# Products of zeros between the full-precision products of the first three chunks

## What was changed

A tile of zeros, 64 x 128, is added and cleared by VectorE at the start. In chunks 0, 1 and 2 a matmul of zeros by zeros is put behind every, every second and every fourth float32 product. Both operands are zero: `mapsT`, of which the columns 0 to 79 are the stationary operand here, is cleared at the start too and filled only in stage 2. The result goes to a PSUM bank that nobody reads at that time. It is 128 columns wide. `CT` is 2, `TILES` 10, `WINDOW` 32, `W2` 80 and `P` 128.

```diff
+EASED = 3
...
+        zeros = sb("zeros", [2 * WINDOW, P])
...
+            dve.memset(zeros[:], 0.0).then_inc(reset, 1)
...
-            dve.wait_ge(reset, 8)
+            dve.wait_ge(reset, 9)
...
+            def ease(count):
+                for n in range(count):
+                    pe.matmul(weight_bank[0:W2, 0:P], mapsT[:, 0:W2], zeros[:], start=True, stop=True)
...
                             last = pe.matmul(chunk_bank[s % 2][t][:, 0:width], expo[s % EXPOS][:, r, cols],
                                              rows[s % SLOTS][:, r, 0:width], start=(r == 0), stop=(r == TILES - 1))
+                            if s < EASED and (r, t) != (TILES - 1, CT - 1) and (CT * r + t) % 2 ** s == 0:
+                                ease(1)
...
-            pe.wait_ge(reset, 8)
+            pe.wait_ge(reset, 9)
```

## What the kernel has to compute

```python
v = x.reshape(B, C, N)                        # 4 x 256 x 25600
key_sm = softmax(v, axis=1)
q_sm = softmax(v, axis=2)
vq = einsum('bcn,bdn->bcd', v, q_sm)
out = einsum('bcn,bcd->bnd', key_sm, vq)
y = einsum('bchw,oc->bohw', gamma * out.reshape(x.shape) + x, conv_w) + conv_b
# layer 1: Haar transform of y, 1x1 convolution, batch norm, relu, 7x7 spatial gate,
# channel gate, 1x1 convolution to 4C, batch norm, relu, inverse Haar transform, + y
```

## Where the time went without the edit

| | before |
|---|---|
| time, median of 3 runs | 751.03 us (748.61 to 766.8) |
| time of the profiled execution | 750.66 us |
| its span, first to last instruction, slowest core | 748.9 us |
| spans of the 8 cores | 718.6 to 748.9 us |
| TensorE busy on the slowest core | 701.8 us (94%) |
| VectorE, ScalarE, GpSimd busy | 537.1, 397.0, 409.2 us |
| chain that ended last | 77% TensorE |
| float32 products of stage 1 (L1324) in that chain | 15% of the span |

### One profiled run, no edit

The page is one execution under the profiler, slowest core; times in us unless marked ns, Lnnn a source line. Parts: engine busy times, 40 slices in busy tenths (PEclk is TensorE's granted clock), DMA queues, the critical chain, the costliest instruction groups (busy, mean ns, idle before and its releaser), DMA issues.

```text
span 748.9 us, 12094 instructions; the slowest of 8 cores (718.6 to 748.9 us)
## 1 busy us (share of the span) xinstructions
PE 701.8 (94%) x4647; PEld 664.6 (89%) x4647; DVE 537.1 (72%) x921; ACT 397.0 (53%) x558; POOL 409.2 (55%) x170
## 2 busy tenths in 40 slices
PE   0999999999999899999999799999999999889995
PEld 0788888888888899999999799999998999779995
DVE  5897687697997747475656658476757756578997
ACT  3454464454555455555555457455664553476663
POOL 1765776767895545455555425353555551016776
PEclk9988888888999999999999999999999999989998
DMA  8944424334262474545351743537451610597954
GB/s 229 277 140 141 131 80 141 105 108 140 71 207 87 129 260 152 186 146 203 126 206 60 239 148 141 211 113 273 142 186 31 242 71 1 162 352 234 348 231 185
DMA packets 70200, 124.27 MB, mean 166 GB/s; under 512 B 2736, under 2 KB 60736, under 8 KB 66816
## 3 DMA queue, kind: packets, MB, share of 16 engines
q1 hardware_dynamic: 70144, 123.51, 50.0%
HBM read 97.26 MB, written 26.23 MB: 165 GB/s over the span
## 4 chain that ended last, share of the span: by engine, by line
PE 77%; DVE 12%; DMA 6%; issue 2%; ACT 1%; POOL 1%; SPq 0%; DVEq 0%; ACTq 0%
PE psum L1415 48%; PE psum L1324 15%; PE psum L1329 6%; DMA load_ring<-in_x_keys 4%; PE psum L1468 2%; PE psum L1299 1%; DVE load_ring L714 1%; PE psum L1355 1%; PE psum L1281 1%; DMA more_rows<-in_x_rows 1%; DVE psum L637 1%; DMA sig_all<-sig_scratch 1%; DVE key_max L665 1%; POOL key_lo L998 1%; DVE maps L791 1%
## 5 line engine op out<-in xcount | busy, mean ns | idle before, releaser
L998 POOL TENSOR_TENSOR key_lo<-load_ring,key_hi 128x1024 fp32r<-128x1024 f32 (+1 forms) x57 | 109.2, 1934 | 177.2 <-ACT key_hi L1119 177.2
L1415 PE MATMUL psum<-vq_hi,key_hi 128*128 128x258 f32 x380 | 108.4, 285 | 0.1
L1415 PE MATMUL psum<-vq_hi,key_lo 128*128 128x258 f32 x380 | 107.9, 284 | 0.0
L1415 PE MATMUL psum<-vq_lo,key_hi 128*128 128x258 f32 x380 | 107.7, 283 | 0.0
L1415 PE MATMUL psum<-o_hi,g_hi 128*128 128x320 f32 x320 | 102.2, 319 | 0.0
L1415 PE MATMUL psum<-o_hi,g_lo 128*128 128x320 f32 x320 | 98.9, 309 | 0.0
L1415 PE MATMUL psum<-o_lo,g_hi 128*128 128x320 f32 x320 | 98.9, 309 | 0.0
L1004 POOL TENSOR_TENSOR o_lo<-out,o_hi 128x1280 fp32r<-128x1280 f32 x20 | 79.5, 3976 | 27.7 <-ACT o_hi L1127 27.7
L772 DVE RECIPROCAL attn_inv<-psum 128x2 f32<-128x2 f32 x100 | 17.0, 170 | 107.7 <-PE psum L1415 107.7
L776 DVE SCALAR_TENSOR_TENSOR out<-psum,attn_inv,out 128x256 f32<-128x256 f32 x200 | 87.6, 480 | 3.5
L714 DVE TENSOR_TENSOR load_ring<-load_ring,psum 128x1024 f32<-128x1024 f32 (+1 forms) x60 | 61.8, 1033 | 25.4 <-PE psum L1355 20.3
(11 more groups left out here) (218 smaller groups left out, 1908.7 us busy)
## 6 DMA issues: line engine op xcount, KB each, us to landing
load_ring<-in_x_keys SPq DMA_DIRECT2D x20, 1280.0 KB, 7.5
out<-in_x_pos SPq DMA_DIRECT2D x20, 1280.0 KB, 7.1
y_scratch<-y_out SPq DMA_DIRECT2D x20, 640.0 KB, 3.6
out<-result SPq DMA_DIRECT2D x19, 640.0 KB, 4.5
load_ring<-in_x_rows SPq DMA_DIRECT2D x8, 1280.0 KB, 8.3
early_rows<-in_x_rows SPq DMA_DIRECT2D x4, 1280.0 KB, 8.6
late_rows<-in_x_rows SPq DMA_DIRECT2D x4, 1280.0 KB, 8.7
load_ring<-y_scratch SPq DMA_DIRECT2D x4, 1280.0 KB, 10.7
```

What stands on the lines that cost most here:

```text
L998: pool.tensor_tensor(piece_of(by_place(key_lo_of(s)), n), piece_of(slot4(s % 2), n), piece_of(by_place(key_hi_of(s)), n).bitcast(F32), ALU ...
L1415: last = pe.matmul(dst, a, x, start=(n == 0), stop=(n == 3 * len(pairs_) - 1))
```

## A guess before measuring

TensorE was taken to bound the accumulation stage on the cores setting the time; 729.6 + 7.3 - 3 = 734 us, with 2 us between span and time 736 us. Predicted was 738 us, range 731 to 757.

## Timing with the edit

The edit cost 3.4% of the run time.

The changed kernel took 775.84 us (median of 4 executions, 770.52 to 778.8), the kernel before beside it 750.49 us (748.61 to 766.8). The ratio is 1.034, 95% interval 1.029 to 1.0385: slower. Executions in which one die ran at a low clock for most of the kernel (about 790 us and more; they occur with several of these kernels, the one before too) are left out of every comparison.

A forecast was written before the change was run, and what follows sets the result against it.

The forecast's parts named there:

- the price of a zero product: Chunks 0 to 2: each of 33 added zero products put at 0.22 us of TensorE, 7.3 us in all.
- The 3 us that gaps were to absorb: Accumulation stage: TensorE's waits for VectorE, as before the next chunk's column maxima, would take in 3 us of the zeros.
- The gain that was hoped for: Zeros keep the clock up, sparing the slowest core about 20 us: 736 us; somewhat under half chance for every core.
- The way to the other side: Clock falls all the same in full-rate chunks, for as long; zeros are paid: 758 us at most, about 755 with absorption.

## Looking back

### Why the prediction was wrong

Forecast were 738 us, range 731 to 757, and 0.08 for slower by over 2%; measured were 775.84 us against 750.49 us.

**Main cause.** The products of zeros fill 64 of the array's 128 rows, between products that fill all. This exposed a weight load at every change between the two, and on five of eight cores TensorE stayed at its lower clock level through nearly all of chunk 0, the first 20 products with 19 of zeros between them. Chunk 0 took 37.2 us instead of 13.6 us on the slowest core. With the same 33 zeros on 128 rows it took 15.8 us (80 columns) and 16.9 us (128 columns) on the slowest core. Run side by side, the kernel with 64 rows took 760.59 us, that with 128 rows 733.6 to 738.6 us and the kernel before 753.17 us.

**The step that failed: the price of a zero product.** It was put at 0.22 us, by scaling a product's 0.45 us per 257 columns to 128. That holds for 128 rows (0.22 us measured). For 64 rows a pair, one product and the zeros behind it, took 1.01 us from start to start at full clock, so a zero product cost 0.56 us. In chunk 0 that is 23.1 us on a core that had the full clock from about 24 us on, against 15.8 to 17.1 us with full rows.

**The term that was missing: the half clock at the start.** The kernel before runs its first products at half speed too. On its slowest core two of them take 1.85 us from start to start and the next four 2.83 us, while ten later ones take 4.50 us on an undisturbed core:

```profile
18.88 2.06 PE L1324 MATMUL psum<-more_rows,expo 128*128 128x258 f32 x4 [3.39 <-ACT expo L1055]
20.73 1.06 PE L1299 MATMUL psum<-ident,tile_max 128*128 128x128 f32 x4
21.59 2.83 PE L1324 MATMUL psum<-more_rows,expo 128*128 128x257 f32 x8
```

The clock rises within chunk 0 there. The sum took all products at full clock and didn't ask whether the change could delay that rise. A pair at half clock takes 1.79 us. On a core that stayed there this adds 37.2 - 23.1 = 14.1 us. Real data in the same 64-row shape gave the same 37.2 us; zeros begun only after the clock had risen left it up, and that kernel took 740.8 to 743.1 us. Why the clock rose early on three cores and not on the other five stays open, and so does whether the exposed loads or the half-filled array held it down.

**The 3 us that gaps were to absorb** came out near, by a looser way than was written. With full-row zeros of 128 columns chunks 0 to 2 took 38.4 us (16.87 + 21.50), 4.6 us more than the 33.8 us of an undisturbed core before (13.63 + 20.15), where 33 zeros are 7.3 us. So 2.7 us are missing. Only 1.9 us of idle time of TensorE stood in these chunks of that core, and all of it was filled; the rest was not traced.

**The gain that was hoped for** was forecast with somewhat under half a chance on every core. In the kernel before four of eight cores had a granted clock of 0.81 from about 29 to 188 us, which made them about 20 us slower; the zeros would keep this stretch away, and the time would be 736 us. In the profile of the changed kernel they did not: it came at about 90 us, on and off on all cores, and gave back only 6.5 us in chunks 3 to 19. The full-row zeros took 733.3 to 738.6 us in eight of nine executions, with no core's mean clock below 0.98, which fits this sum for a kernel that wasn't the one changed to. But that the zeros did it is not shown, as the kernel before beside them went without the stretch in four of eleven executions too (730.8 to 732.2 us). In a second comparison the kernel before had it in all seven executions (753.17 us) and full-row zeros in none of three (733.6, 736.2 and 738.6 us). Nor do the zeros' values explain it: real data in the small shape had none of the stretch in four executions, and the changed kernel, run once more, none either. With zeros in chunks 1 and 2 alone, three of four executions had it. That the start of chunk 0 decides about it fits these runs, but was not isolated.

**What 33 products on 64 rows cost by themselves** is seen where neither side has the stretch: with real data in the same shape the kernel took 762.67 us, the kernel before beside it 731.9 us in its four fastest executions. Of these 31 us chunk 0 has 23.6 us (37.24 against 13.63 us on an undisturbed core of the kernel before) and chunks 1 and 2 have 6.4 us (26.55 against 20.15 us). In 775.84 against 750.49 us both sides had a stretch at 0.81 besides: chunks 3 to 19 took 178.74 and 185.22 us, and 166.5 us without it.

**The way to the other side** was named as 758 us, the zeros paid at 0.22 us each and the stretch kept. It missed the mechanism and 18 us of the time. About 14 us of the gap between 775.84 us and the repeat's 760.59 us is the alternating clock in chunks 3 to 19 (178.74 against 165.00 us), and what decides about that stays open.

The Trainium skill, "TensorE: Matmul & The Clock Gate", Part 1, section "Seeing it yourself", describes a current limiter that brings a die to 13/16 of its clock when three of its cores multiply densely, and says all-zero operands don't trip it. The level agrees (0.81). But in the kernel before only cores 2 and 3 of their die, and 4 and 5 of theirs, had it, and cores 0, 1, 6 and 7 did not, so the whole die is not what this trace shows.

### What to carry to other kernels

Before a filler matmul is put into TensorE's stream, give it the row count of its neighbours, and take its price from a pair of starts in that surrounding, not from its columns. A stream of 64-row and 128-row products in turn stayed at half clock here for up to 37 us after the start, and once the clock had risen it did not fall; put no such pairs there before it has risen. Where the granted clock says 1.00 from the first instruction, check it by the start-to-start time of one shape early and late.

### What the runs showed of the hardware

- Row count breaks the overlap of weight loads, 80 columns instead of 128 do not: a float32 pair (128 rows by 257 columns, then zeros) took 0.66 us with 128 x 80 or 128 x 128 zeros and 1.01 us with 64 x 80, at full clock, and 1.29 and 1.79 us at half clock.
- TensorE can be "busy" for 37 us without a gap in the records and stay at its lower level; four transposes on all rows preceded the rise on core 2 (22.68 us), but the same four did not bring it on core 4 (21.61 us), where it came once two products stood between zeros (56.91 us). The profile's granted clock read 1.00 all that time. With the clock up, it stayed up under the same pattern for the rest of chunk 0, on all eight cores.
- The stretch at 0.81 is not fixed by the program: among executions of the kernel before on one chip it was on no core (730.8 us), on two or on four (about 750 us).
